# A gated delta-rule layer with a feed-forward block: the opening, and the order of all steps, rebuilt

**Profile.** How to read it: one execution, slowest core, us unless ns; L and a number is a source line. 1 busy time by engine, 2 the same in 40 slices (tenths; PEclk the granted TensorE clock), 3 DMA queues, 4 the chain that set the end, 5 groups by cost and what they waited for, 6 DMA issues and landing times.

```text
span 586.9 us, 15682 instructions; the slowest of 8 cores (579.2 to 586.9 us)
## 1 busy us (share of the span) xinstructions
PE 536.2 (91%) x5667; PEld 479.3 (82%) x5667; DVE 501.2 (85%) x1006; ACT 435.5 (74%) x1225; POOL 382.2 (65%) x453
## 2 busy tenths in 40 slices
PE   2588899999999999999999999999999999997996
PEld 2366778889798888889888979888898889886795
DVE  0887698889899999899999889999989889875675
ACT  2375779887968986877987796898686798765463
POOL 2368657586786848486858677684847475464564
PEclk9768899999999999999999999999999999999999
DMA  6154120222020203102022202020100000000001
GB/s 173 52 160 146 36 74 2 91 90 90 21 92 20 92 22 128 52 23 89 1 90 93 90 19 93 20 90 20 56 19 2 20 2 20 2 19 2 1 2 37
DMA packets 10794, 31.53 MB, mean 54 GB/s; under 512 B 1376, under 2 KB 3680, under 8 KB 10720
## 3 DMA queue, kind: packets, MB, share of 16 engines
q1 hardware_dynamic: 10576, 30.48, 16.2%
q10 hardware_dynamic: 144, 0.07, 0.0%
HBM read 29.95 MB, written 0.59 MB: 52 GB/s over the span
## 4 chain that ended last, share of the span: by engine, by line
PE 75%; ACT 11%; DVE 6%; issue 5%; DMA 2%; POOL 1%; SPq 0%; POOLq 0%; DVEq 0%; ACTq 0%
PE ps L540 15%; PE ps L554 7%; PE ps L714 7%; PE ps L688 5%; PE ps L662 5%; PE ps L572 4%; PE ps L593 4%; PE ps L675 4%; PE ps L647 4%; PE ps L615 3%; PE ps L604 3%; PE ps L621 3%; PE ps L745 2%; PE ps L653 2%; DMA wraw<-in_Wqkvz 2%
## 5 line engine op out<-in xcount | busy, mean ns | idle before, releaser
L1021 DVE SCALAR_TENSOR_TENSOR conv<-ps,par,conv 128x510 f32<-128x510 f32 (+1 forms) x192 | 140.8, 742 | 3.0 <-ACT conv L820 2.7
L540 PE MATMUL ps<-xb,wb 128*128 128x512 f32 x384 | 108.8, 421 | 6.9 <-POOL wb L1230 5.0
L540 PEld LDWEIGHTS ps<-xb,wb 128*128 128x128 f32 x384 | 70.7, 198 | 20.2 <-POOL wb L1230 5.2
L1069 DVE CAST_PREDICATED pl<-maskpar,ps 128x512 f16<-128x512 uint16 x96 | 67.6, 704 | 15.9 <-PE ps L604 15.2
L1230 POOL TENSOR_TENSOR wb<-wraw,wb 128x512 fp32r<-128x512 f32 x48 | 61.4, 1281 | 27.1 <-DVE wb L1009 23.2
L874 ACT ACTIVATE t<-ps 128x512 f16<-128x512 f32 x96 | 58.4, 609 | 25.0 <-PE ps L615 22.9
L1235 POOL TENSOR_TENSOR wo<-wo_raw,wo 128x512 fp32r<-128x512 f32 x16 | 20.5, 1280 | 71.0 <-DVE wo L1014 71.0
L820 ACT ACTIVATE conv<-ps,par 128x512 f32<-128x512 f32 x64 | 45.8, 715 | 28.1 <-PE ps L540 27.7
L878 ACT ACTIVATE u<-ps 128x512 f16<-128x512 f32 x96 | 58.5, 610 | 1.5
L1293 POOL TENSOR_TENSOR xo<-xo,zs 128x512 f32<-128x512 f32 (+1 forms) x34 | 41.4, 1219 | 19.2 <-DVE xo L1120 15.6
L714 PE MATMUL ps<-wo,xt 128*128 128x256 f32 x384 | 53.4, 287 | 0.0
(11 more groups left out here) (158 smaller groups left out, 1532.0 us busy)
## 6 DMA issues: line engine op xcount, KB each, us to landing
wraw<-in_Wqkvz SPq DMA_DIRECT2D x16, 768.0 KB, 4.5
decays<-rows_scratch SPq DMA_DIRECT2D x16, 512.0 KB, 3.9
wo_raw<-in_W_out SPq DMA_DIRECT2D x16, 256.0 KB, 2.7
ff_raw<-in_WdownT SPq DMA_DIRECT2D x1, 1024.0 KB, 5.8
ff_raw<-in_WupT SPq DMA_DIRECT2D x1, 1024.0 KB, 5.1
ff_raw<-in_WgateT SPq DMA_DIRECT2D x1, 1024.0 KB, 4.8
xo<-in_xT SPq DMA_DIRECT2D x1, 512.0 KB, 5.5
yacc<-in_x_tok SPq DMA_DIRECT2D x1, 512.0 KB, 13.2
```

Of the source, the lines that this page charges most:

```text
L540: last = nc.tensor.matmul(proj_bank[c][:, :], wb[a % 2][:, pw, k, c * D:(c + 1) * D], xb[:, px, k * S:(k + 1) * S], start=(i == 0), stop=( ...
L1021: nc.vector.scalar_tensor_tensor(out=conv[c][:, back:S], in0=proj_bank[c][:, 0:S - back], scalar=tap(c, back, a), in1=conv[c][:, back:S], ...
L1069: nc.vector.copy_predicated(halves(pl[l], l, 0), mask[:, None, :, :].broadcast_to([128, NU, C // (4 << l), 2 << l]), packed(p_bank, l)).th ...
```

**Old kernel.**

| | us |
|---|---|
| median of 3 runs | 588.71 |
| lowest and highest | 585.39, 601.12 |
| the profiled execution's own time | 588.77 |
| its span, slowest core (3) | 586.9 |
| spans of the 8 cores | 579.2 to 586.9 |

**Task.**

```python
qkvz = hidden_states @ W_qkvz;  ba = hidden_states @ W_ba          # per key head: q, k, two v, two z; b and a
mixed = silu(conv(concat[q, k, v]))                                # 4 taps along the sequence
beta = sigmoid(b);  g = -exp(A_log) * softplus(a + dt_bias)
q, k = l2norm(q), l2norm(k)
# per head and chunk
g = cumsum(g);  decay = tril(exp(g_i - g_j))
M = -tril((k_beta @ k.T) * decay, -1);  T = inverse(eye - M)
v_new = T @ v_beta;  k_cumdecay = T @ (k_beta * exp(g))
# scan over the chunks
vn = v_new - k_cumdecay @ state
out = (q * exp(g)) @ state + ((q @ k.T) * decay) @ vn
state = state * exp(g_last) + (k * exp(g_last - g)).T @ vn
# after it
x = layernorm(x + (rmsnorm(out * silu(z)) * norm_weight) @ W_out)
x = layernorm(x + (silu(x @ up.T) * (x @ gate.T)) @ down.T)        # ternary up, gate, down
```

**Modification.** Head 0 is projected from the raw float32 weights and x (two products for each bank in place of six), and its weights come in three separate loads; `wb[0]` is first filled for head 2. The gate chain is run twice, first for head 0 alone and then for heads 1 to 15. The decay rows of head 0 are made by transposes of its own sums on TensorE (`first_rows`) and added by VectorE (`first_column`), with no load from the scratch. Twelve products of constants (`warm`) are issued on TensorE before the gate products. `load_wout` for head 0 moves to the start. `ORDER`, `START` and `TAIL` are new throughout; `START` now reaches into head 2 and further loads and columns, and `TAIL` begins within head 12.

```diff
+WARM = 12
+GATE_HEADS = ((0, 1), (1, NK))
@@ START
-    ("load_rows", 0, 0), ("g_ba",), ("g_soft",), ("x_split",), ("split_high", 0, 0), ("project", 0, K), ("conv", 0, K, 1),
-    ("split_low", 0, 0), ("project", 0, Q), ("g_sums",), ("split_low", 0, 1), ("conv", 0, K, 2), ("split_low", 0, 2),
...
+    ("load_wout", 0, 0), ("warm",), ("x_split",), ("g_exp", 0), ("g_exp", 1), ("tap", 0, K), ("g_ba",), ("tap", 0, Q),
+    ("silu", 0, K), ("mask_row", 0, 0), ("tap", 0, V0), ("g_soft", 0), ("conv", 0, K, 1), ("conv", 0, K, 2), ("silu", 0, Q),
+    ("project", 0, K), ("project", 0, Q), ("g_sums", 0), ("mask_row", 0, 1), ("tap", 0, V1), ("conv", 0, K, 3),
+    ("conv", 0, Q, 1), ("rnorm", 0, K), ("g_first", 0), ("project", 0, V0), ("conv", 0, Q, 2), ("split_low", 1, 0),
...
@@ SyncE, loads
+            sp.dma_start(piece(wraw[0], 0), piece(io["Wqkvz"][0], 0)).then_inc(w0_in[0].sem, 16)
             sp.dma_start(alog_dt[:, :, :].rearrange("p w n -> p (w n)"),
                          io["alog_dt"].broadcast_to([128, 2 * NV])).then_inc(alog_in.sem, 16)
-            sp.dma_start(wraw[0][:, :, :], io["Wqkvz"][0]).then_inc(wraw_in[0].sem, 16)
             sp.dma_start(par[:, :], io["par"]).then_inc(par_in.sem, 16)
+            sp.dma_start(piece(wraw[0], 1), piece(io["Wqkvz"][0], 1)).then_inc(w0_in[1].sem, 16)
+            sp.dma_start(piece(wraw[0], 2), piece(io["Wqkvz"][0], 2)).then_inc(w0_in[2].sem, 16)
+            sp.wait_ge(w0_in[0].sem, 16)
             sp.dma_start(wraw[1][:, :, :], io["Wqkvz"][1]).then_inc(wraw_in[1].sem, 16)
             sp.dma_start(maskpar[:, :], io["masks"]).then_inc(masks_in.sem, 16)
+            sp.wait_ge(w0_in[2].sem, 16)
             sp.dma_start(yacc[:, :, :], io["x_tok"].rearrange("(n p) h -> p n h", p=128)).then_inc(y_in.sem, 16)
...
@@ TensorE
+            def warm():
+                pe.wait_ge(made.sem, 1)
+                for _ in range(WARM):
+                    nc.tensor.matmul(warm_bank[:, 0:128], ones[:, :], ones[:, :], start=True, stop=True)
...
+            def first_rows(g):
+                if g == g0:
+                    pe.wait_ge(cum_ready.sem, 1)
+                for u in range(4):
+                    n, h = 2 * g + u // R, u % R
+                    last = nc.tensor.transpose(first_rows_bank[g][:, u * C:(u + 1) * C], gcum[:, n, h:h + 1].broadcast_to([128, C]), ident)
+                last.then_inc(first_rows_mm.sem, 1)
...
             def project(a, c):
...
+                if a == 0:
+                    for k in range(KT):
+                        last = nc.tensor.matmul(proj_bank[c][:, :], wraw[0][:, k, c * D:(c + 1) * D], xraw[:, k, :],
+                                                start=(k == 0), stop=(k == KT - 1))
+                else:
+                    for i, (k, pw, px) in enumerate(PASSES):
+                        last = nc.tensor.matmul(proj_bank[c][:, :], wb[a % 2][:, pw, k, c * D:(c + 1) * D],
+                                                xb[:, px, k * S:(k + 1) * S], start=(i == 0), stop=(i == len(PASSES) - 1))
...
@@ VectorE
+            def first_column(g):
+                ve.wait_ge(rowv_ready.sem, 1)
+                ve.wait_ge(first_rows_mm.sem, g + 1)
+                nc.vector.tensor_tensor(group(decay_at(0), g), four(first_rows_bank[g]),
+                                        rowv[:, 0, 4 * g:4 * g + 4, None].broadcast_to([128, 4, C]), ALU.add).then_inc(column_added.sem, 1)
```

More of the change, by code:

```diff
@@ L101 @@
[L101 to L105, removed]
@@ L111 @@
[L111 to L115, removed]
@@ new lines @@
+    + at(-1, ("ks_mm", 1)) + at(0, ("vt", 1), ("t_mm", 0)) + at(-2, ("x_low", g1)) + at(3, ("load_raw", 0))
+    + at(0, ("u_mm", 0), ("turn", V0)) + at(-2, ("gate", g1)) + at(1, ("conv", K, 2)) + at(0, ("t_copy", 2))
+    + at(-1, ("qs_mm", 1)) + at(0, ("u_copy", 2)) + at(-1, ("residual", 1)) + at(0, ("p_mm", 1)) + at(1, ("split_low", 2))
+    + at(-1, ("y", 1)) + at(3, ("column", g1)) + at(1, ("conv", Q, 1)) + at(-1, ("y_copy", 2), ("o_square", g0))
+    + at(2, ("split_high", 0)) + at(0, ("rnorm", Q), ("p", 1)) + at(-2, ("out_mm", g1)) + at(0, ("t_mm", 1), ("u_mm", 1))
@@ new lines @@
+    + at(0, ("t_copy", 5), ("u_copy", 5)) + at(3, ("mask_row", g1)) + at(1, ("decay", 0)) + at(-1, ("out", 2))
+    + at(0, ("p", 5), ("p_mm", 4), ("u_mm", 3)) + at(1, ("conv", V1, 2)) + at(-1, ("ks_mm", 3), ("x_low", g0))
+    + at(1, ("conv", V0, 2), ("squares", Q)) + at(-1, ("o_square", g1)) + at(1, ("spread", 0)) + at(0, ("t_mm", 4))
+    + at(1, ("rounded", g0)) + at(-1, ("intra_mm", 2), ("out", 3)) + at(2, ("split_high", 2)) + at(-1, ("y", 3))
+    + at(1, ("conv", V0, 3)) + at(0, ("p_mm", 5)) + at(1, ("conv", V1, 3)) + at(-1, ("added", g0)) + at(1, ("z", g0))
@@ new lines @@
+    + at(-1, ("x_copy", g1)) + at(0, ("fix_mm", g0), ("residual", 0)) + at(-1, ("gate", g0)) + at(1, ("silu", V1))
+    + at(2, ("tap", Q)) + at(0, ("fix_mm", g1)) + at(1, ("t_copy", 0), ("rnorm", K)) + at(-1, ("o_rnorm", g0))
+    + at(1, ("u_first", g0), ("project_z", g0), ("project_z", g1)) + at(-1, ("o_norm", g0)) + at(1, ("vt", 0))
+    + at(0, ("y", 0)) + at(2, ("project", K)) + at(1, ("attn", g1)) + at(0, ("low", g1), ("q_part", 1))
+    + at(1, ("t_first", g0)) + at(2, ("split_low", 0)) + at(1, ("u_first", g1), ("u_copy", 0), ("t_first", g1))
@@ L140 @@
[L140 to L144, removed]
@@ new lines @@
+    ("conv", 0, V0, 3), ("conv", 0, V1, 1), ("g_soft", 1), ("spread", 0, 0), ("project_z", 0, 0), ("conv", 0, V1, 2),
+    ("g_sums", 1), ("decay", 0, 0), ("split_high", 1, 0), ("z", 0, 0), ("conv", 0, V1, 3), ("keys", 0, 0), ("split_high", 1, 1),
+    ("split_high", 1, 2), ("diagonal", 0, 1), ("g_factors",), ("g_rows",), ("column", 1, 0), ("gram", 0, 0), ("column", 1, 1),
+    ("system", 0, 0), ("silu", 0, V0), ("rounded", 0, 0), ("rounded", 0, 1), ("silu", 0, V1), ("system", 0, 1),
+    ("mask_row", 1, 0), ("tap", 1, K), ("gram", 0, 1), ("column", 2, 0), ("attn", 0, 0), ("mask_row", 1, 1), ("presets",),
@@ new lines @@
+    ("key_tokens", 1, 0), ("u_copy", 0, 4), ("silu", 1, Q), ("t_mm", 0, 3), ("u_mm", 0, 3), ("p_mm", 0, 4), ("rnorm", 1, K),
+    ("column", 3, 0), ("t_copy", 0, 5), ("u_copy", 0, 5), ("conv", 1, V1, 1), ("decay", 1, 0), ("squares", 1, Q), ("p", 0, 5),
+    ("project", 1, V1), ("conv", 1, V0, 3), ("split_low", 2, 0), ("t_mm", 0, 4), ("u_mm", 0, 4), ("conv", 1, V1, 2),
+    ("keys", 1, 0), ("load_rows", 2, 0), ("p_mm", 0, 5), ("t_mm", 0, 5), ("u_mm", 0, 5), ("conv", 1, V1, 3), ("rounded", 1, 0),
@@ new lines @@
+    ("u_mm", 1, 3), ("q_part", 0, 3), ("t_copy", 1, 5), ("u_copy", 1, 5), ("kw", 1, 0), ("conv", 2, V0, 1), ("update_mm", 0, 2),
+    ("p", 1, 4), ("decay", 2, 0), ("project", 2, V1), ("squares", 2, Q), ("residual", 0, 3), ("o_square", 0, 1),
+    ("load_raw", 1, 0), ("load_rows", 5, 0), ("p_mm", 1, 4), ("keys", 2, 0), ("conv", 2, V0, 2), ("out", 0, 2),
+    ("mask_row", 4, 0), ("ks_mm", 0, 3), ("spread", 2, 0), ("intra_mm", 0, 2), ("p", 1, 5), ("rounded", 2, 0),
+    ("conv", 2, V0, 3), ("z", 2, 0), ("t_mm", 1, 4), ("x_low", 0, 0), ("conv", 2, V1, 1), ("u_mm", 1, 4), ("rounded", 2, 1),
@@ new lines @@
+    ("y", 0, 3), ("silu", 2, V0), ("wo_split_low", 0, 0), ("o_turn", 0, 0), ("conv", 2, V1, 2), ("y_copy", 1, 0), ("p_mm", 1, 5),
+    ("mask_row", 4, 1), ("gate", 0, 0), ("split_high", 3, 2), ("qs_mm", 0, 3), ("t_mm", 1, 5), ("out", 0, 3),
+    ("split_low", 2, 2), ("conv", 2, V1, 3), ("resid", 1, 0), ("u_mm", 1, 5), ("silu", 2, V1), ("tap", 3, K), ("added", 0, 0),
+    ("z", 2, 1), ("intra_mm", 0, 3), ("resid", 1, 1), ("o_rnorm", 0, 0), ("resid_mm", 1, 0), ("system", 2, 0), ("rnorm", 2, K),
+    ("attn", 2, 0), ("system", 2, 1), ("load_raw", 4, 0), ("fix", 1, 0), ("x_copy", 0, 1), ("turn", 2, Q), ("tap", 3, Q),
@@ L157 @@
[L157 to L165, removed]
-    ("o_rnorm", LAST, 1), ("ff_silu", 0, 1), ("o_norm", LAST, 1), ("ff_rstd", 0, 0), ("gate", LAST, 2), ("ff_turn", 0),
@@ new lines @@
+    ("t_mm", LAST - 1, 0), ("q_part", 13, 1), ("turn", LAST - 1, V0), ("u_mm", LAST - 1, 0), ("split_low", LAST, 1),
+    ("qs_mm", 13, 1), ("t_copy", LAST - 1, 1), ("p_mm", LAST - 1, 1), ("gate", 12, 1), ("y", 13, 1), ("u_copy", LAST - 1, 1),
+    ("out_mm", 12, 1), ("vt", LAST - 1, 1), ("diagonal", LAST - 1, 0), ("o_rnorm", 12, 1), ("out", 13, 0), ("x_low", 12, 1),
+    ("residual", 13, 1), ("t_mm", LAST - 1, 1), ("t_copy", LAST - 1, 2), ("o_square", 13, 0), ("u_copy", LAST - 1, 2),
+    ("update_mm", 13, 1), ("y_copy", 13, 2), ("intra_mm", 13, 1), ("p_mm", LAST - 1, 2), ("conv", LAST, K, 2),
@@ new lines @@
+    ("conv", LAST, Q, 1), ("conv", LAST, Q, 2), ("p", LAST - 1, 3), ("conv", LAST, Q, 3), ("u_copy", LAST - 1, 4),
+    ("project", LAST, V0), ("x_copy", 13, 0), ("update_mm", 13, 2), ("gate", 13, 0), ("q_part", 13, 3), ("t_mm", LAST - 1, 3),
+    ("silu", LAST, Q), ("u_copy", LAST - 1, 5), ("split_low", LAST, 2), ("state", 13, 2), ("project", LAST, V1),
```

(99 more changed lines are left out.)

253 lines of the change are left out of this document (142 added, 111 removed).

**Estimate beforehand.** From 75 us on TensorE was taken to bound the kernel, with its idle time and slow clock in the opening to be won: 8 + 5 + 2 = 15 us less, so 574 us, between 565 and 584 us.

**Outcome.** Run time went down by 1.7%.

The changed kernel takes 577.34 us (median of 4 runs, 575.96 to 578.19) where the kernel before takes 588.71 us (median of 3 runs, 585.39 to 589.32). All times given here are medians of fast runs: nine slow ones, in which cores of a die ran at a lower granted clock (one of the kernel before, at 601.12 us, and eight of the experiments), are left out. The ratio of the kernels is 0.9834, with a 95% interval of 0.981 to 0.9858: 1.7% less, about 10 us; the two medians alone differ by 11.4 us. The time lies inside the predicted range, and short of the forecast of 574 us.

A forecast was written before the change was run, and what follows sets the result against it.

The forecast's parts named there:

- TensorE's idle time and clock in the opening are what can be won: First 75 us: 23 us idle plus about 9 us of busy time stretched by a low granted clock, some 32 us at stake.
- Head 0's inversion would start 12 us earlier, at 33 to 36 us: Opening: the inversion's first product, at 47.05 us before, would come at 33 to 36 us, some 12 us earlier.
- 8 us less idle time and 5 us less stretching by the clock: Opening, on TensorE: 8 us less idle and 5 us less stretching, as heads 1 and 2 follow at TensorE's rate.
- TensorE has work from the start, by the constant products: Opening: TensorE has work from the start, given as the reason for the estimates of idle time and 5 us less stretching.
- One slower float32 product in place of three is about even: Head 0's projections in the opening: one slower float32 product replaces three, at about even cost.
- The new order of loop and tail gives 2 us: Loop and tail: the loop has 1.3 us idle in 35, so its order takes little; with the tail, 2 us.
- The rival that was named: Loop: TensorE waits 1.5 us more for each of some 12 heads, 18 us against 12 from the opening; 595 us.

**Why the prediction was right in its time, and where its step failed.**

The kernel became 1.7% faster (ratio 0.9834, 577.34 us) where 574 us was forecast: the direction and the range (565 to 584 us) held, the gain was put too high, at 15 us where about 10 were measured, and one step of the sum was wrong. The larger chance, 0.62, had been given to a gain of over 2%, and 0.34 to what came. That the time came so near is partly luck: the opening was put too high (13 us, and 4.9 came), loop and tail too low (2 us, and 4.8 came).

**The main cause.** Two causes, about half each, carry the gain of 9.7 us of the median core (of the eight in the profiled execution). The first is the lighter opening in its new order: head 0 is projected in float32 without waiting for splits, and its gates are computed ahead of those of the other heads. With the splits put back the kernel took 582.52 us, with one gate chain for all heads 582.38 us, and with both 584.57 us; with both, head 1's inversion began at 79.4 us, against 71.7 in the changed kernel and 77.6 before, so the whole gain ahead of head 1 was gone although loads, decay rows on chip and the new order of steps had stayed. The second is the new order of the loop and the tail: with the old order there the kernel took 583.83 us, and the stretch from head 2's inversion to the end went from 469.4 to 473.2 us (474.2 before).

**TensorE's idle time and clock in the opening are what can be won.** Right in kind, half right in place. TensorE's idle time on the slowest core fell from 50.7 to 36.5 us and its busy time stayed (536.2 and 537.7 us). But of the 14.2 us less idle time only 10.2 lie in the first 75 us, of which the constant products fill 4.9, and half of the median core's gain arose behind the opening.

**Head 0's inversion would start 12 us earlier, at 33 to 36 us.** This is the step that failed. The first product of that inversion starts at 43.7 us on the median core, against 43.4 before (on the slowest core at 45.1 us, against 47.1). The projections did start at 10.6 us; but the new order lets VectorE do the other heads' gates (24.5 to 31.4 us on the slowest core), more of the convolutions and six presets (2.1 us) before it. The prediction took the parts that head 0 no longer needs off its path without asking what the new list puts there instead, though the new `START` lists the second gate chain ahead of head 0's keys. Taking that chain away from there was not enough: with it behind the keys they came at 26.6 us in place of 33.1, and the inversion's first product at 48.6 us, since TensorE then waited for the late gates.

The gain appears one head later: from head 0's first copy of the inversion to head 1's it is 26.2 us where it was 31.7. That short way stayed, with 26.0 to 26.9 us, in all six kernels in which some part of the change was undone or moved, and all six had the new order of the opening (one with the other heads' gates moved in it), the decay rows on chip and the new order of the loads. So it belongs to these, most likely to the order, which was not put back by itself. What the lighter work of head 0 does is to keep its own inversion from starting later in that order: with splits and the single gate chain both put back, its first copy came at 52.5 us in place of 45.5. The clock has a part in the 31.7 us of before: the five cores with a mean granted clock of 0.77 or 0.78 from 45 to 60 us took 31.9 to 32.1 us, the three with 0.89 to 1.00 took 29.1 to 30.2, which is still 3 to 4 us more than after.

**8 us less idle time and 5 us less stretching by the clock.** The sum of 13 us was mis-sized: by the start of head 2's inversion the median core is 4.9 us ahead. On the slowest cores it is 7.9 us (112.6 to 104.7), so part of what was read from the slowest core's trace before was that core's own lateness: its first tap came at 18.5 us, when the earliest core's came at 14.4. Idle time in the first 75 us fell by 10.2 us, but by 5.3 without the constant products. Computed as in the prediction, the stretching on the slowest core of each profile, over 75 us, went from 10.2 to 7.9 us. Both are too small: before the first change that the trace shows, the granted clock reads 1.00 whatever the level. In the kernel before, the slowest core's first split products of head 0 took 628 ns each at a reading of 1.00, as they did later at 0.50, and 387 to 397 ns each once the level had risen.

**TensorE has work from the start, by the constant products.** They matter little: without them the kernel took 578.15 us, a difference within the noise of the ratios. They bring the first convolution tap forward by 3.0 us, and 1.1 us of that is left at head 1.

**One slower float32 product in place of three is about even.** Nearly, and for TensorE alone it is the dearer form. A bank of 512 columns takes four float32 records, which start 0.43 us apart at full clock and 0.85 at half, or six split ones, 0.23 and 0.43 us apart: 1.7 us against 1.4 at full clock, 3.4 against 2.6 at half. What the float32 form takes away is the wait for the splits. With the splits put back the kernel loses 3.2 us on cores where nothing else happens. On the other four GpSimd's decay columns then run beside VectorE's presets, a preset copy takes up to 1.26 us in place of 0.42, and the loss is 7.1 us. The Trainium skill, "SBUF — State Buffer", section "SBUF: two separate sides", says that VectorE in a two-port mode and GpSimd share a port pair that whoever comes first holds for its whole instruction; the trace agrees in that the copies last about as long as the GpSimd operation beside them (1.25 us beside 1.21, 0.86 beside 0.83); no row shows the mode of a copy.

**The new order of loop and tail gives 2 us.** Too small: with the old order of both, 3.8 us of the 4.8 us gained there were lost again. The idle time of 1.3 us in 35 us was read as leaving little, but over 11 heads 0.2 us each is 2.2 us. The tail, where TensorE was idle 11.7 of the last 92 us, was not looked at; behind head 13 the gain is 2.6 us, of which that run shows 1.6.

**The ways to be slower.** The rival that was named, a loop order that makes TensorE wait 1.5 us more for each head, did not come: the loop runs 0.2 us per head faster.

**What stays open.** How much the new order of the opening, the on-chip decay rows and the order of the loads are worth by themselves was not tried, and 1.0 of the 4.8 us gained behind head 2 is not accounted for. Between heads 1 and 2 the change brought a new wait that differs from core to core: GpSimd waits for a later head's decay rows to land, 0.9 to 1.9 us on three cores of the changed kernel and 1.8 to 2.8 us on four with the old order of loop and tail, where the load took 8.6 us on one of these cores and 4.1 on one without the wait. Of the 6.4 us that the median core lost in that run 2.6 lie ahead of head 2's inversion, and this wait is part of them; why it was longer there stays open.

**What to carry to other kernels.**

When a change takes work off a chain in an in-order schedule, follow in the new list what each engine does in the freed time; the head start may appear at a later stage or not at all. Moving one producer's chain later moves every queue that holds a consumer of it: putting the other heads' gates behind head 0's keys made those keys 6.5 us earlier and the kernel about 5 us slower (582.30 us), since the transpose of the gate rows stands in TensorE's queue ahead of the next products. Read all cores before sizing a gain, because the slowest core's trace holds its own bad luck (3 of 12.7 us here).

**What the runs showed of the hardware.**

- A float16 copy of 128x1024 on VectorE takes 0.42 us alone and 1.26 us beside a GpSimd addition of two SBUF tensors (1.2 us). Which cores were hit differed within one execution: four of eight with the splits put back, and there the six copies took 4.2 to 5.5 us in place of 2.1. These cores ended about 4 us later than the others in the mean.
- A table load of ScalarE took 1.28 us each time, and three of them stood between head 0's squares and its gate rows.
- TensorE's granted clock reads 1.00 up to the first change that the trace shows, also where no product has run yet and where products run slowly. The gate products took 3.65 us at that reading on an engine that had been idle, and 1.9 to 2.9 us after the constant products; the first two float32 records of head 0 took 1167 and 1061 ns without the constant products, at a reading of 1.00, and 648 and 592 ns with them on six of eight cores. So the duration of a known product is the surer sign of the level there.
- From 30 to 35 us of the changed kernel the slowest core's granted clock was 0.50, the lower of the two levels (1.2 of 2.4 GHz), after TensorE had waited behind VectorE's gate chain; from 40 us on it was 1.00.
- A bank's four float32 records of 128x512 start 0.43 us apart at full clock and 0.85 us at half; the six of its split form 0.23 and 0.43 us apart.
